# Gram stage of a cross-attention kernel: the first chunk of z loaded in two halves, two of its blocks by fp32 matmuls

### What is the reference?

```python
g_x = _conv1x1(g_w, g_b, x_2).transpose(0, 2, 1)          # x_2 is z
theta_x = _conv1x1(theta_w, theta_b, x).transpose(0, 2, 1)
phi_x = _conv1x1(phi_w, phi_b, x_2)
W = jnp.einsum('bnc,bcm->bnm', theta_x, phi_x) / phi_x.shape[-1]
y = jnp.einsum('bnm,bmc->bnc', W, g_x).transpose(0, 2, 1)
wy = _conv1x1(w_w, w_b, y)
inv_std = jax.lax.rsqrt(bn_var + EPS)
wy = bn_gamma[None, :, None] * (wy - bn_mean[None, :, None]) * inv_std[None, :, None] + bn_beta[None, :, None]
return wy + x
```

### Which lines change?

Chunk 0 is loaded as two transfers of 256 columns (128 KB), columns 256 to 511 first. Each has its own semaphore; ScalarE rounds the half that comes first and VectorE the other. Five warm-up matmuls remain of seven. Behind them two fp32 matmuls of unrounded values make block (2, 3) and block (0, 2) of chunk 0 whole, and the matmuls of rounded values for rows 0 and 2 leave that block out of chunk 0 (and two columns of ones out of the high and low passes of the other chunks). So in chunk 0, row 0 has 260, 130 and 256 columns in its three passes, where it had 390, 260 and 384; row 2 has 130, 130 and 128, where it had 260, 260 and 256.

```diff
@@ -35,7 +35,7 @@
     IB = CI // P
     HB = CB // 2
     BW = P + 2
-    WARM_UP = 7
+    WARM_UP = 5
     BY_CHUNK = 6
 
 
@@ -44,6 +44,8 @@
     COLS = columns.shape[1]
 
 
+
+    WHOLE_LAST = [0, 2]
     S_BLOCKS = [slice(0, 3), slice(1, 4), slice(2, 4), slice(0, 4, 3)]
 
     MIRRORED = [(0, 1), (0, 2), (1, 2), (1, 3), (2, 3), (3, 0)]
@@ -132,6 +134,7 @@
 
         params_loaded, rows_loaded = sem("params_loaded"), sem("rows_loaded")
         z_loaded = [sem(f"z_loaded{n}") for n in range(NB)]
+        z_first_loaded = [sem(f"z_first_loaded{k}") for k in range(2)]
         x_loaded = [[sem(f"x_loaded{j}_{h}") for h in range(NH)] for j in range(CB)]
         g_loaded, theta_w_loaded, w_loaded = (sem(f"{n}_loaded") for n in ("g_w", "theta_w", "w_w"))
         phi_loaded = [sem(f"phi_w_loaded{k}") for k in range(2)]
@@ -227,7 +230,10 @@
                 sp.dma_start(phiT[:, PHI_HALF[k], :], phi_wT[k]).then_inc(phi_loaded[k], 16)
 
 
-            for n in range(NB):
+            for k in (1, 0):
+                half = slice(k * HB * P, (k + 1) * HB * P)
+                sp.dma_start(ZT[:, 0, half], ctxT[0:P, half]).then_inc(z_first_loaded[k], 16)
+            for n in range(1, NB):
                 sp.dma_start(ZT[:, n, :], ctxT[n * P:(n + 1) * P, :]).then_inc(z_loaded[n], 16)
                 if n == 3:
                     sp.dma_start(cols[:, :], columns).then_inc(params_loaded, 16)
@@ -257,7 +263,7 @@
 
         def scalar_program(act):
             def round_first_z():
-                nc.scalar.copy(Z_high[:, 0, 0:HB, 0:P], z_blocks(0)[:, 0:HB, :])._wait_ge(z_loaded[0], 16).then_inc(z_first_rounded, 1)
+                nc.scalar.copy(Z_high[:, 0, HB:CB, 0:P], z_blocks(0)[:, HB:CB, :])._wait_ge(z_first_loaded[1], 16).then_inc(z_first_rounded, 1)
 
             def round_z(n):
                 nc.scalar.copy(Z_high[:, n, :, 0:P], z_blocks(n))._wait_ge(z_loaded[n], 16).then_inc(z_rounded, 1)
@@ -397,7 +403,7 @@
                     Z_high[:, n, :, 0:P].rearrange("p (a b) c -> p a b c", b=2)).then_inc(z_split, 1)
 
             def round_first_z():
-                nc.vector.tensor_copy(Z_high[:, 0, HB:CB, 0:P], z_blocks(0)[:, HB:CB, :])._wait_ge(z_loaded[0], 16).then_inc(z_first_rounded, 1)
+                nc.vector.tensor_copy(Z_high[:, 0, 0:HB, 0:P], z_blocks(0)[:, 0:HB, :])._wait_ge(z_first_loaded[0], 16).then_inc(z_first_rounded, 1)
 
             def double_z(n):
                 nc.vector.tensor_scalar(doubled_blocks(n), Z_low[:, n, 1:3, :].bitcast(f32), 2.0, None,
@@ -601,16 +607,36 @@
                                                 stop=(n == len(blocks) - 1 and q == len(PASSES) - 1))
                 return last
 
+            def gram_whole(i):
+
+                last = S_BLOCKS[i].stop - 1
+                nc.tensor.matmul(s_bank(i)[:, s_bank(i).shape[1] - 1, 0:P], ZT[:, 0, i * P:(i + 1) * P],
+                                 ZT[:, 0, last * P:(last + 1) * P], start=True, stop=False)
+
+            def whole_made(n, i):
+                return 1 if n == 0 and i in WHOLE_LAST else 0
+
+            def row_parts(n, i, blocks, at):
+
+                if i not in WHOLE_LAST:
+                    return Z_high[:, n, blocks, :], s_bank(i)[:, at, :]
+                size = (at.stop - at.start - whole_made(n, i)) * BW - (0 if whole_made(n, i) else 2)
+                return (Z_high[:, n, :, :].rearrange("p a b -> p (a b)")[:, blocks.start * BW:blocks.start * BW + size],
+                        bank[S_BANK[i]][:, at.start * BW:at.start * BW + size])
+
             def gram_high(n, i):
-                nc.tensor.matmul(s_bank(i), Z_high[:, n, i, 0:P], Z_high[:, n, S_BLOCKS[i], :],
-                                 start=(n == 0), stop=False)
+                moving, dst = row_parts(n, i, S_BLOCKS[i], slice(0, s_bank(i).shape[1]))
+                nc.tensor.matmul(dst, Z_high[:, n, i, 0:P], moving, start=(n == 0 and i not in WHOLE_LAST), stop=False)
 
             def gram_low(n, i):
-                nc.tensor.matmul(s_bank(i)[:, THIRD_AT[i], :], Z_low[:, n, LOW_AT[i], :],
-                                 Z_high[:, n, THIRD_PASS[i], :], start=False, stop=False)
+                moving, dst = row_parts(n, i, THIRD_PASS[i], THIRD_AT[i])
+                nc.tensor.matmul(dst, Z_low[:, n, LOW_AT[i], :], moving, start=False, stop=False)
 
             def gram_by_low(n, i):
-                mm = nc.tensor.matmul(s_bank(i)[:, :, 0:P], Z_high[:, n, i, 0:P], Z_low[:, n, LOW_OF_ROW[i], :],
+                lows, made = LOW_OF_ROW[i], whole_made(n, i)
+                if made:
+                    lows = slice(lows.start, lows.stop - 1, lows.step)
+                mm = nc.tensor.matmul(s_bank(i)[:, 0:s_bank(i).shape[1] - made, 0:P], Z_high[:, n, i, 0:P], Z_low[:, n, lows, :],
                                       start=False, stop=(n == NB - 1))
                 if n == NB - 1:
                     mm.then_inc(s_filled, 1)
@@ -665,6 +691,10 @@
 
 
 
+            pe.wait_ge(z_first_loaded[1], 16)
+            gram_whole(2)
+            pe.wait_ge(z_first_loaded[0], 16)
+            gram_whole(0)
             pe.wait_ge(ones_columns_made, 1)
             for n in range(BY_CHUNK):
                 if n == 0:
```

### Where does the old version spend its time?

How to read it: one execution, slowest core, us unless ns; L and a number is a source line. 1 busy time by engine, 2 the same in 40 slices (tenths; PEclk the granted TensorE clock), 3 DMA queues, 4 the chain that set the end, 5 groups by cost and what they waited for, 6 DMA issues and landing times.

```text
span 61.8 us, 989 instructions; the slowest of 8 cores (55.4 to 61.8 us)
## 1 busy us (share of the span) xinstructions
PE 58.0 (94%) x306; PEld 53.1 (86%) x306; DVE 38.8 (63%) x87; ACT 30.1 (49%) x59; POOL 1.9 (3%) x7
## 2 busy tenths in 40 slices
PE   2999999999999999999999999999999999999920
PEld 3999999999999889999988998888888888888910
DVE  0049099995639699495999699700974544444730
ACT  3733448827089787932898960903994000000000
POOL 3000000000005200000000000000000000000000
PEclk9999998888888888888888888888888888888886
DMA  0695999899799992000000000000000044444462
GB/s 0 164 196 195 305 306 249 325 342 346 222 359 361 351 346 114 0 0 0 11 5 0 0 0 0 0 0 0 0 0 0 0 170 170 159 174 186 171 249 91
DMA packets 4613, 8.60 MB, mean 139 GB/s; under 512 B 640, under 2 KB 1024, under 8 KB 4608
## 3 DMA queue, kind: packets, MB, share of 16 engines
q1 hardware_dynamic: 4032, 7.62, 39.4%
q10 hardware_dynamic: 576, 0.92, 4.0%
HBM read 6.43 MB, written 2.10 MB: 138 GB/s over the span
## 4 chain that ended last, share of the span: by engine, by line
PE 94%; DVE 1%; issue 0%
PE bank L600 36%; PE bank L636 20%; PE bank L605 9%; PE bank L613 8%; PE bank L609 7%; PE bank L664 5%; PE bank L725 5%; PE bank L621 1%; DVE ZT L479 1%; PE bank L707 0%; PE bank L627 0%
## 5 line engine op out<-in xcount | busy, mean ns | idle before, releaser
L600 PE MATMUL bank<-Z_high,L_high 128*128 128x512 f32 (+1 forms) x36 | 11.4, 404 | 0.0
L479 DVE SCALAR_TENSOR_TENSOR ZT<-bank,scale,X 128x512 f32<-128x512 f32 (+1 forms) x9 | 6.2, 691 | 5.4 <-PE bank L600 5.3
L600 PEld LDWEIGHTS bank<-Z_high,L_high 128*128 128x128 f32 x36 | 7.6, 219 | 1.3
L605 PE MATMUL bank<-Z_high 128*128 128x390 f32 (+1 forms) x32 | 8.3, 356 | 0.0
L613 PE MATMUL bank<-Z_low,Z_high 128*128 128x384 f32 (+1 forms) x32 | 7.5, 328 | 0.0
L600 PE MATMUL bank<-Z_high,L_low 128*128 128x512 f32 (+1 forms) x18 | 7.3, 404 | 0.0
L636 PE MATMUL bank<-X_high,thetaT_high 128*128 128x512 f32 x16 | 7.1, 446 | 0.0
L636 PE MATMUL bank<-X_low,thetaT_high 128*128 128x512 f32 x16 | 6.9, 433 | 0.0
L636 PE MATMUL bank<-X_high,thetaT_low 128*128 128x512 f32 x16 | 6.9, 432 | 0.0
L609 PE MATMUL bank<-Z_high,Z_low 128*128 128x260 f32 x32 | 6.9, 312 | 0.0
L605 PEld LDWEIGHTS bank<-Z_high 128*128 128x128 f32 x32 | 6.5, 225 | 0.1
(11 more groups left out here) (85 smaller groups left out, 97.9 us busy)
## 6 DMA issues: line engine op xcount, KB each, us to landing
ZT<-ctxT_dram SPq DMA_DIRECT2D x8, 256.0 KB, 5.5
X<-x_dram SPq DMA_DIRECT2D x8, 256.0 KB, 9.3
out_dram<-ZT SPq DMA_DIRECT2D x4, 256.0 KB, 2.4
out_dram<-ZT ACTq DMA_DIRECT2D x3, 256.0 KB, 2.2
thetaT<-theta_wT_dram SPq DMA_DIRECT2D x1, 512.0 KB, 8.2
phiT<-phi_wT_dram SPq DMA_DIRECT2D x2, 256.0 KB, 9.2
gT<-g_wT_dram SPq DMA_DIRECT2D x1, 512.0 KB, 9.9
wT<-w_wT_dram SPq DMA_DIRECT2D x1, 512.0 KB, 10.9
```

Of the source, the lines that this page charges most:

```text
L479: nc.vector.scalar_tensor_tensor(out=stage[:, j, start:start + size], in0=bank[OUT_BANK[n]][:, 0:size], scalar=scale[:, j:j + 1], in1=X[:, ...
L600: last = nc.tensor.matmul(dst, stationary(s), moving(m), start=(n == 0 and q == 0), stop=(n == len(blocks) - 1 and q == len(PASSES) - 1))
L605: nc.tensor.matmul(s_bank(i), Z_high[:, n, i, 0:P], Z_high[:, n, S_BLOCKS[i], :], start=(n == 0), stop=False)
```

### How long did it take before?

| what | us |
|---|---|
| median of 3 runs | 63.67 (63.51 to 63.75) |
| the profiled execution's own time | 63.39 |
| its span on the slowest core (core 3) | 61.8 |
| TensorE matmul busy, share of the span | 58.0 (94%) |
| VectorE / ScalarE busy | 38.8 / 30.1 |
| spans of cores 0 and 1, mean granted clock | 55.4 and 57.5, 0.998 and 1.000 |
| spans of cores 2 to 7, mean granted clock | 61.1 to 61.8, 0.838 to 0.842 |

### What was expected?

TensorE was taken to bound the kernel from its first warm-up matmul to its end. Fewer columns save 0.54 us, against Gram matmuls starting 0 to 0.2 us later: 0.35 us net, 63.3 us, between 62.8 and 64.4.

### Faster or slower?

Faster: a run takes 6.2% less time than it did.

| | before | after |
|---|---|---|
| median of 6 runs, us | 63.53 (63.21 to 63.75) | 59.41 (59.18 to 59.92) |
| ratio | | 0.9375, 95% interval 0.934 to 0.941 |
| the profiled execution's own time | 63.39 | 59.54 |
| span on the slowest core | 61.8 | 57.9 (core 2) |
| TensorE matmul busy | 58.0 | 54.0 |

Times are medians of all runs; the ratios and their intervals leave out runs over 1.5% above the fastest of their kernel, and runs in which one half of the chip was over 1% longer at a lower clock.

What follows compares the result with a forecast made beforehand.

Steps and rivals of the forecast that it cites:

- The prediction's sum: Whole kernel: 0.54 us from fewer columns, against a Gram start 0 to 0.2 us later; 0.35 us net, 63.3 us.
- swapping two warm-up matmuls for two fp32 Gram matmuls costs nothing: TensorE's start: two warm-up matmuls (0.95 us) go and two fp32 matmuls of the same shape replace them, at no cost.
- the second half lands when the whole chunk did, and the Gram matmuls start 0 to 0.2 us later: Load of chunk 0: second half lands about when the whole chunk did; Gram matmuls start 0 to 0.2 us later.
- one more transfer delays chunk 1 by 0.45 us, and that is absorbed: Load of chunk 1: rounded from 4.51 us, needed at 6.95 us, so a delay of 0.45 us is absorbed.
- a further risk: Loads: chunk 1 slips behind the gap that opens before chunk 2 lands, and stalls TensorE; no size or chance given.
- 780 columns fewer give 0.54 us: Six matmuls of chunk 0 lose one 128 to 130 column block each: 0.24 + 0.18 + 0.12, or 0.54 us.
- The prediction's strongest way to the other side: Chunk 0: rounded 128 or 130 column matmuls cost like fp32, four dearer by 0.7 us, kernel 64.2 us; slower overall 0.37.

Runs made afterwards that it cites:

- the last profile: Kernel after, unchanged, against the kernel before, for the second time on the fifth chip: 60.77 us (60.39 to 61.04) against 59.56 us (59.13 to 60.45).

### Why was the prediction wrong: the time came from the clock, and the change itself costs time?

The forecast was 63.3 us (62.8 to 64.4), a gain of 0.35 us; the time was 59.41 us for 63.53 us.

**The main cause of the measured difference is the granted clock.** In the profile of before, six of eight cores run at 0.81 from 9 or 10 us to the end (mean 0.84, spans of 61.1 to 61.8 us), and the two others at 1.00 need 55.4 and 57.5 us. In the profile of after all eight run at 1.00 and need 56.1 to 57.9 us. The kernel before, unchanged, took 59.06 us on another chip where its clock stayed at 1.00, and the changed one 59.46 us there. The prediction's sum started from the measured 63.67 us and so took the clock of before as given for both kernels; that step failed, and it is worth more than the whole difference (63.53 us for 59.06 us, 4.5 us, with the kernel before unchanged).

**Whether the change raised the clock is not settled.** Each part of it by itself (two warm-up matmuls fewer, the load in halves, the matmuls), and the whole with seven warm-ups, ran on a chip that lowers the clock to 0.81 from 11 to 16 us on for 8 to 15 us: the profiles of all four have a mean of 0.95 to 0.975, as the kernel before has there. On two further chips the unchanged pair had like clocks. One sign points the other way: a pair of neighbouring cores kept its clock at 0.995 or more in 6 of 32 cases (8 runs of 4 pairs) with after and in 1 of 52 with before, on the one chip where this happened at all. A later and more scattered step to 2.4 GHz may make the fall rarer. In the first comparison the six runs of before, three of them from an earlier measurement, took 63.21 to 63.75 us, while in six of six runs of after all cores stayed at 0.997 or more. If both kernels ran on one chip there, chance from run to run is no likely reason, and the change would have kept the clock up; but no chip is on record for them. So it stays open, as no later chip lowered the clock of before to its end.

**Step: swapping two warm-up matmuls for two fp32 Gram matmuls costs nothing.** Wrong. Where nothing holds them up they do take what the two warm-up matmuls took (0.92 us for 0.95 us). But they must wait for data, which warm-up matmuls need not. TensorE idled 0.3 to 1.2 us ahead of them on six of the eight cores, and on five of these six its step from 1.2 to 2.4 GHz came only between 8.5 and 10.7 us, for 4.0 to 6.3 us on seven of eight cores before. With two warm-up matmuls fewer and nothing else, the kernel took 61.87 us for 59.30 us; the swap by itself was not run.

**Step: the second half lands when the whole chunk did, and the Gram matmuls start 0 to 0.2 us later.** Too small: the first Gram matmul of rounded values started 0.4 us later by the medians of the cores (4.98 us for 4.58 us), and at 5.59 us on the core that waited 1.16 us for the second half.

**Step: one more transfer delays chunk 1 by 0.45 us, and that is absorbed.** Wrong by a factor of four: rounding of chunk 1 began at 5.35 to 7.4 us, for 4.4 to 5.2 us, 2.0 us later by the medians of the cores. Nor was it absorbed: TensorE waited for it 1.39 us on one core and 0.24 us on another, and on the other six chunk 0, in part or whole at 1.2 GHz, ended after that rounding. With the split load alone the kernel took 60.69 us for 59.30 us. Its loads pause after 295 KB on one core, with chunk 1 behind the pause, for about 560 KB with one load. The prediction named this slip as a further risk and gave it no price.

**Step: 780 columns fewer give 0.54 us.** Mis-sized: 0.21 us at 1.2 GHz (the groups of chunk 0 went from 1.22, 0.86 and 1.07 us to 1.11, 0.86 and 0.97 us). Only two of the six shortened matmuls, those that went from 390 to 260 and from 384 to 256 columns, became faster. A matmul of rounded values with 128 or 130 columns takes as long as one with 260: the weight loads of core 3 after start at 5.19, 5.41, 5.62, 5.84 and 6.05 us, whether 130 or 260 columns follow. The prediction's strongest way to the other side had such a matmul cost as much as an fp32 one (0.476 us at 1.2 GHz), which was too much. These matmuls alone, with one load and seven warm-ups, changed nothing that could be measured (59.49 us for 59.30 us, ratio 0.994 to 1.007).

**At equal clocks the change is slower.** 59.46 us for 59.06 and 59.14 us on one chip (where the kernel before differed from itself by 1.9%), 60.98 for 59.22, 61.19 for 59.87 and 60.77 for 59.56 us on two others: 0.3 to 1.8 us more, 4.1 us less in the first comparison. The median core is the steadier measure. With clocks of 1.00 it spanned 55.8 us with before, and 57.1 us with after on the same chip and 56.8 us in the first comparison; on the two others it was 0.75 to 1.45 us more with after. The slowest core differs less at a clock of 1.00 because before, too, mostly has one core of eight that steps to 2.4 GHz late (57.8 us with the step at 10.5 us, 54.9 to 56.2 us with it between 4.0 and 7.1 us, in one run).

### What carries over to other kernels?

Look at the granted clock of every core before believing a difference, and put a surprising gain on a second chip; where the slowest of eight cores is the metric, compare the median core too: here a kernel ran in 63.5 or 59.1 us unchanged, and a change that costs 1.2 to 1.8 us on two chips measured as a gain of 4.1 us. Let warm-up matmuls need no data and reach until the first real ones can start; here work that waited for a load was no substitute. Count how many transfers stand ahead of the second tile as well as the first.

### What did the runs show of the hardware?

- The fall to 0.81 came in pairs of neighbouring cores: cores 0 and 1 of before at 1.00 beside cores 2 and 3 at 0.84, cores 6 and 7 of the last profile at 1.00 beside 4 and 5 at 0.98. The Trainium skill, "TensorE: Matmul & The Clock Gate", Part 1, tells of a peak-current limiter that takes a whole die to 13/16 (81%) within about 5 to 20 us of a third core's dense matmuls and holds it while the load lasts. The level and the time of the fall (9.3 to 19 us) agree with the traces, and in the first profile of before the 0.81 held to the end. The whole die does not agree, nor does the holding elsewhere: on three chips the clock was back at 1.00 after 6 to 15 us with TensorE still fully busy, and in both profiles from another it did not fall, with eight cores busy.
- The step from 1.2 to 2.4 GHz came anywhere between 4 and 10.5 us over the eight cores of one run of the kernel before, with its seven warm-up matmuls. The core that stepped at 10.5 us spanned 57.8 us, the others 54.9 to 56.2 us. The Trainium skill, "TensorE: Matmul & The Clock Gate", Part 1, says that the moment varies from run to run, by 0.5 us either way; the spread over the cores here is 6 us.
- The weight load and matmul of a rounded 128 x 130 operand are issued every 0.215 us at 1.2 GHz, the same as for 260 columns.
